# The mixing pipeline in another order, with identity products on TensorE in five of its waits

## The chip, the cores and the metric

The kernel runs on one core of one Trainium2 chip. The metric is the device time of one execution in microseconds. TensorE is called PE, VectorE DVE, ScalarE ACT, GpSimd POOL and SyncE SP. A stretch's granted clock is TensorE's clock as a share of 2.4 GHz; 0.50 is 1.2 GHz.

## The reference

Two layers over x of shape (2, 1024, 128). Each layer is a token mixer and a mixture of experts, each with a residual and a layer norm behind it. The change lies in the first mixer and in the first experts' weights. Cut to what matters:

```python
h = rmsnorm(x, ln1_w); sh = shift(h)                 # shift: by one token
k, v = mix(h, sh, mix_k) @ W_key, mix(h, sh, mix_v) @ W_value
r = sigmoid(mix(h, sh, mix_r) @ W_recept)
wkv = wkv_scan(k, v, -exp(time_decay), time_first)   # a recurrence over the tokens, per channel
x = x + (r * wkv) @ W_out
h = rmsnorm(x, ln2_w); sh = shift(h)
k2 = square(relu(mix(h, sh, mix_k2) @ W_key2))       # 128 -> 512
out = x + sigmoid(mix(h, sh, mix_r2) @ W_recept2) * (k2 @ W_value2)
x = layernorm(x0 + out)                              # then: top-2 routing, eight experts 128 -> 512 -> 128
```

The second layer (hashed attention, dense gated experts) follows and is not touched.

## The kernel before, in words

The 2048 tokens are taken in NC = 4 chunks of 512, two per sequence; four tiles of 128 tokens make a chunk. Every engine has its own instruction stream, written out by hand in `mixing` as a prologue, a loop over steps s = 0 to 3 and a tail; engines meet only in semaphores, and an engine works strictly in its written order. So a wait holds everything behind it on that engine. No planner sets the order.

The stations of a chunk c, with the function names of the code:

- ACT `first_squares`, POOL `rsqrt_of_squares(c, 0)` (two tiny instructions, L225 and L227), ACT `first_norm`, PE `turn_h` (four transposes into bank 0), ACT `take_h`: h transposed, hT(c).
- PE `kvr`: three products of 512 columns, each of two parts (now and before), into banks 1 to 3. ACT `exps`: two Exp of the first and a Tanh of the third.
- DVE `recurrence`: clip (L416), two products, two scans, den (L428), num (L430, which signals `num_ready`), RECIPROCAL (L432), product (L433), gate (L437, which signals `y_ready`).
- PE `out` (products with W_out, and with the identity to add x) into bank 4, ACT `take_out`, `second_squares`, POOL `rsqrt_of_squares(c, 1)`, ACT `second_norm`, PE `turn_h2` into bank 0, ACT `take_h2`: hT2(c). POOL `both` adds x and the new x (L237).
- DVE `mix`, PE `keys` (four products and the receptance, into banks 5 and 6 in turn), ACT `relu`, `square` on DVE and ACT, ACT `receptance`, PE `value` (32 instructions, bank 7), DVE `add` with the statistics, POOL `rsqrt_of_variance`, DVE `norm`.
- For the router: PE `turn_tokens` (bank 0), ACT `take_tokens` (xT in fp32, then xh in fp16), PE `logits`, ACT `take_logit`, DVE `low_tokens` (xl = xT − xh). With all logits there, `route` picks the two experts on DVE, and `experts` begins.

An fp32 product is two instructions in the trace, a transpose one.

Besides, the first experts' weights are split into an fp16 high part and an fp16 remainder, expert by expert: ACT `high_part` writes w0h = 256 raw, and POOL `low_part` scales raw in place (L70) and subtracts (L72) to w0l. In the code before POOL does this for all eight experts: expert 0 before the loop, 1 to 4 behind `num_ready` of steps 0 to 3, expert 5 behind the last squares, 6 and 7 behind the last norm. `clear` on POOL (three large memsets) follows, because its tiles share raw's memory.

The orders around the change, per step s. PE: value(s−2), [turn_tokens(s−3)], kvr(s+1), [logits(s−3)], turn_h(s+2), out(s), keys(s−1), turn_h2(s). ACT: first_squares(s+2), [tokens], exps(s+1), first_norm(s+2), take_h(s+2), high_part(s+1), take_out(s), two relus of s−1, second_squares(s), two relus, second_norm(s), square and receptance of s−1, take_h2(s). DVE: recurrence(s), mix(s−1), add(s−2), square(s−1), norm(s−2).

Of the kernel before, what the change touches and what calls it, by code (L numbers as in the profile page):

```python
# [6 lines left out]
ALU = mybir.AluOpType  # L7
# [59 lines left out]
def low_part(nc, pool, g, e):  # L67

    pool.wait_ge(g.w0h_ready, e + 1)
    nc.gpsimd.tensor_scalar(g.raw0[:, e, :], g.raw0[:, e, :], W_SCALE, 1.0, ALU.mult, ALU.mult).then_inc(g.raw0_scaled, 1)  # L70
    pool.wait_ge(g.raw0_scaled, e + 1)
    nc.gpsimd.tensor_tensor(g.w0l[:, e, :], g.raw0[:, e, :], g.w0h[:, e, :], ALU.subtract).then_inc(g.w0l_ready, 1)  # L72


def high_part(nc, act, g, e):
# [5 lines left out]
def mixing(nc, g, a, ctx, passing):  # L81
# [133 lines left out]
    def gpsimd(pool, tokens):  # L215
        nc.gpsimd.memset(g.ident[:, :], 0.0).then_inc(ident_ready, 1)
        pool.wait_ge(ident_ready, 1)
        nc.gpsimd.affine_select(out=g.ident[:, :], in_=g.ident[:, :], compare_op=ALU.not_equal, fill=1.0,
                                base=0, pattern=[[-1, P]], channel_multiplier=1).then_inc(ident_ready, 1)
        nc.gpsimd.memset(g.minus_half[:, :], -0.5).then_inc(ident_ready, 1)  # L220
        pool.wait_ge(ident_ready, 3)

        def rsqrt_of_squares(c, i, squares, done, n):
            pool.wait_ge(squares, TPC * (c + 1))
            nc.gpsimd.tensor_scalar(ms[:, i, tiles(c)], ss[:, i, tiles(c)], 1.0 / C, RMS_EPS, ALU.mult, ALU.add).then_inc(ms_ready, 1)  # L225
            pool.wait_ge(ms_ready, n)
            nc.gpsimd.tensor_tensor(rstd[:, i, tiles(c)], ms[:, i, tiles(c)], g.minus_half[:, 0:TPC], ALU.pow).then_inc(done, 1)  # L227

        def rsqrt_of_variance(c, n):
            pool.wait_ge(mv_ready, c + 1)  # L230
            nc.gpsimd.tensor_scalar(vare[:, c % 2, :], mv[:, c % 2, :, 1], 1.0, LN_EPS, ALU.mult, ALU.add).then_inc(ms_ready, 1)
            pool.wait_ge(ms_ready, n)
            nc.gpsimd.tensor_tensor(rs[:, c % 2, :], vare[:, c % 2, :], g.minus_half[:, 0:TPC], ALU.pow).then_inc(rs_ready, 1)

        def both(c):
            pool.wait_ge(hx2_ready, c + 1)
            nc.gpsimd.tensor_tensor(chunk(g.x1, c), chunk(g.x1, c), chunk(g.x0, c), ALU.add).then_inc(both_ready, 1)  # L237

        for c in range(2):
            rsqrt_of_squares(c, 0, ss_ready, rstd_ready, c + 1)  # L240
        tokens.gpsimd(pool)
        low_part(nc, pool, g, 0)
        n = 2
        for s in range(NC):
            if s + 2 < NC:
                n += 1
                rsqrt_of_squares(s + 2, 0, ss_ready, rstd_ready, n)
            pool.wait_ge(num_ready, s + 1)
            low_part(nc, pool, g, 1 + s)
            if s >= 1:  # L250
                both(s - 1)
            n += 1
            rsqrt_of_squares(s, 1, ss2_ready, rstd2_ready, n)
            if s >= 2:
                n += 1
                rsqrt_of_variance(s - 2, n)
        both(NC - 1)
        n += 1
        rsqrt_of_variance(2, n)
        pool.wait_ge(sq_ready, vector_squares(NC - 1))  # L260
        low_part(nc, pool, g, 5)
        n += 1
        rsqrt_of_variance(3, n)
        pool.wait_ge(normed, NC)
        low_part(nc, pool, g, 6)
        low_part(nc, pool, g, 7)

    def squares(act, src, i, done, c):
        for t in range(c * TPC, (c + 1) * TPC):
# [3 lines left out]
    def scalar(act, tokens):  # L273
# [83 lines left out]
        for s in range(NC):  # L357
            if s + 2 < NC:
                first_squares(s + 2)
            if s >= 3:  # L360
                tokens.take_tokens(act, s - 3)
                tokens.take_logit(act, s - 3)
            if s + 1 < NC:
                exps(s + 1)
            if s + 2 < NC:
                first_norm(s + 2)
                take_h(s + 2)
            high_part(nc, act, g, 1 + s)
            take_out(s)
            if s >= 1:  # L370
                relu(s - 1, (0, 1))
            second_squares(s)
            if s >= 1:
                relu(s - 1, (2, 3))
            second_norm(s)
            if s >= 1:
                square(s - 1)
                receptance(s - 1)
            take_h2(s)
        high_part(nc, act, g, 5)  # L380
        relu(3, range(HC))
        receptance(3)
        tokens.take_tokens(act, 1)
# [8 lines left out]
    def vector(dve, tokens):  # L392
# [107 lines left out]
        square(3)  # L500
        norm(2)
        tokens.low_tokens(dve, 1)
        add(3)
        tokens.low_tokens(dve, 2)
        norm(3)
        tokens.low_tokens(dve, 3)

    def tensor(pe, tokens):
# [27 lines left out]
        def out(c):  # L536
            if c == 0:
                pe.wait_ge(w_ready, 5)
            if c >= 1:
                pe.wait_ge(x1_ready, c)  # L540
            pe.wait_ge(y_ready, c + 1)
            for i in range(TPC):
                tok = slice(i * P, (i + 1) * P)
                nc.tensor.matmul(out_ps[:, tok], yT[:, c % 2, tok], w_o[:, :], start=True, stop=False)
                last = nc.tensor.matmul(out_ps[:, tok], g.ident[:, :], g.x0[:, c * TPC + i, :], start=False, stop=True)
            last.then_inc(out_ready, 1)

        def turn_h2(c):
            pe.wait_ge(hx2_ready, c + 1)
            pe.wait_ge(hT_ready, min(c + 3, NC))  # L550
            if c >= 1:
                pe.wait_ge(hT2_ready, c)
            if c >= 3:
                pe.wait_ge(tokens.logit_ready, c - 2)
            for i in range(TPC):
                last = nc.tensor.transpose(turn_ps[:, i * P:(i + 1) * P], hx2[:, c % 2, i, :], g.ident[:, :])
            last.then_inc(turned2, 1)
# [20 lines left out]
        def value(c):  # L578
# [7 lines left out]
                                            w_v2[:, k, :], start=(k == 0), stop=(k == HC - 1))  # L586
            last.then_inc(val_ready, 1)

        pe.wait_ge(ident_ready, 2)
        pe.wait_ge(rows_in, 16 * 10)  # L590
        nc.tensor.transpose(pb[:, 7, 0:NCOLS], rows[0:NCOLS, :], g.ident[0:NCOLS, 0:NCOLS]).then_inc(cols_turned, 1)
        turn_h(0)
        kvr(0)
        turn_h(1)
        for s in range(NC):
            if s >= 2:
                value(s - 2)
            if s >= 3:
                pe.wait_ge(hT2_ready, s)
                tokens.turn_tokens(pe, s - 3, normed)  # L600
            if s + 1 < NC:
                kvr(s + 1)
            if s >= 3:
                tokens.logits(pe, s - 3)
            if s + 2 < NC:
                turn_h(s + 2)
            out(s)
            if s >= 1:
                keys(s - 1)
            turn_h2(s)  # L610
        value(2)
        keys(3)
        pe.wait_ge(hT2_ready, NC)
        tokens.turn_tokens(pe, 1, normed)
        tokens.logits(pe, 1)
        value(3)
        tokens.turn_tokens(pe, 2, normed)
        tokens.logits(pe, 2)
        tokens.turn_tokens(pe, 3, normed)
        tokens.logits(pe, 3)  # L620

# [8 lines left out]
def route(nc, g, a, ctx):  # L630
# [29 lines left out]
    gT = xT[0:E, :]  # L660
    pb = g.pb
    turn_ps = pb[:, 0, :]
    logit_ps = pb[:, 0, 0:TPC * E].rearrange("p (t e) -> p t e", e=E)
    within_ps = pb[:, 5, 0:E * TOPK * NT]
    total_ps = pb[:, 5, 256:256 + E * TOPK * NT]

    w_in = sem("ro_w_in")
    turned = sem("ro_turned")
    xT_ready = sem("ro_xT_ready")
    xh_ready = sem("ro_xh_ready")  # L670
    logit_made = sem("ro_logit_made")
    stage.logit_ready = logit_ready = sem("ro_logit_ready")
    consts_ready = sem("ro_consts_ready")
# [91 lines left out]
    def turn_tokens(pe, c, normed):  # L765
        pe.wait_ge(normed, c + 1)
        if c >= 1:
            pe.wait_ge(logit_ready, c)
        for i in range(TPC):
            last = nc.tensor.transpose(turn_ps[:, i * P:(i + 1) * P], g.x0[:, c * TPC + i, :], g.ident[:, :])  # L770
        last.then_inc(turned, 1)

    def logits(pe, c):
        if c == 0:
            pe.wait_ge(w_in, 32)
        pe.wait_ge(xT_ready, c + 1)
        pe.wait_ge(xh_ready, c + 1)
        for i in range(TPC):
            t = c * TPC + i
            last = nc.tensor.matmul(logit_ps[:, i, :], xT[:, t * P:(t + 1) * P], w_g[:, :], start=True, stop=True)  # L780
        last.then_inc(logit_made, 1)
# [77 lines left out]
def experts(nc, g, a, ctx):  # L859
# [24 lines left out]
    def hidden_tensor(pe, q):  # L884
        c, e = q // E, q % E
        x = slice(c * CH, (c + 1) * CH)
        if c == 0:
            pe.wait_ge(g.w0l_ready, e + 1)
        for k in range(HC):
            n = q * HC + k  # L890
            if n >= RING:
# [90 lines left out]
def layer0_rest(nc, g, a, pj, pr):  # L982

    with ExitStack() as ctx:
# [39 lines left out]
        def _(dve):  # L1024
# [4 lines left out]
            def beside(dve, q, part):  # L1029
                ro.beside_vector(dve, q, part)  # L1030
                if part == 0:
                    return
                if q == 5:
                    pj.take_weights(dve, pb[:, 6, :], pb[:, 7, :])
                for c in range(CPB + 1):
# [377 lines left out]
def sides(nc, g, ctx):  # L1413
# [17 lines left out]

    def clear(pool):

        pool.wait_ge(g.w0l_ready, E)
        nc.gpsimd.memset(qs[:, :, :, :], 0.0).then_inc(cleared, 1)
        nc.gpsimd.memset(ks[:, :, :, :], 0.0).then_inc(cleared, 1)
        nc.gpsimd.memset(va[:, :, :, :, :], 0.0).then_inc(cleared, 1)
# [869 lines left out]
def globals_(nc, ctx, g):  # L2307
# [25 lines left out]
    g.calm = sb("calm", [P, 1])  # L2333
    g.raw0_scaled = sem("raw0_scaled")
    g.w0l_ready = sem("w0l_ready")
    g.w0h_ready = sem("w0h_ready")
    g.q = sb("q", [P, NG, GT, HPG, DH])
    g.v = sb("v", [P, NG, GT, HPG, DH])
# [64 lines left out]
```

## Time and profile before

| | us |
|---|---|
| median of 3 runs | 866.59 (865.44 to 867.87) |
| profiled execution | 866.72 |
| its span | 865.2 |
| PE, ACT, DVE, POOL busy | 763.4, 609.1, 541.6, 80.0 |
| mean granted clock | 0.961 |

The mixing pipeline fills the first 134 us, the routing some 13 more; the rest is the experts and the second layer. Times below count from the start of the span. In a timeline a row is an instruction or a run of like ones; in square brackets stands how long its engine was idle before it and what ended that.

### The profile page before, as it was taken

How to read it: one execution, taken by the hardware profiler on the slowest of the kernel's cores; microseconds unless marked ns; L12 is line 12 of the kernel's file. 1: busy time of each engine (PE TensorE's matmuls, PEld its weight loads, DVE VectorE, ACT ScalarE, POOL GpSimd, SP SyncE). 2: the span in 40 equal slices, each digit the busy share in tenths (PEclk: the TensorE clock that was granted, in tenths of full speed). 3: DMA queues.
4: the chain of work that ended last, by engine and by line, in shares of the span. 5: the costliest groups of instructions: out<-in, count | busy, mean ns of one | idle time of the engine just before them, and what ended most of it. 6: DMA issues, size and time to landing. Idle time of an engine off the chain costs nothing.

```text
span 865.2 us, 15245 instructions
## 1 busy us (share of the span) xinstructions
PE 763.4 (88%) x5339; PEld 382.9 (44%) x5339; DVE 541.6 (63%) x1143; ACT 609.1 (70%) x957; POOL 80.0 (9%) x87
## 2 busy tenths in 40 slices
PE   5578567999998988998986999989999999999996
PEld 2345454777776665232222223223444444444442
DVE  3967887677877885435463142434767777776675
ACT  5454435789897775999996999998565565565553
POOL 2433434000000000000000000000000000000000
PEclk9799797999999998999998999999999999999999
DMA  7100000000000002101110100000000000000000
GB/s 237 47 1 1 0 1 8 1 2 2 2 2 2 1 2 74 37 2 38 38 34 6 37 25 13 2 1 1 0 1 1 0 13 1 0 13 1 0 13 13
DMA packets 18107, 14.49 MB, mean 17 GB/s; under 512 B 1093, under 2 KB 14840, under 8 KB 18040
## 3 DMA queue, kind: packets, MB, share of 16 engines
q1 hardware_dynamic: 18040, 13.60, 5.1%
q8 instruction: 42, 0.69, 0.3%
q14 instruction: 25, 0.20, 0.1%
HBM read 12.55 MB, written 1.05 MB: 16 GB/s over the span
## 4 chain that ended last, share of the span: by engine, by line
PE 33%; ACT 14%; issue 10%; DVE 3%; POOL 0%; DVEq 0%; POOLq 0%; ACTq 0%
PE pb L2198 13%; ACT ex_scores L1724 13%; PE pb L2184 7%; PE pb L1862 6%; PE pb L1836 3%; PE pb L1464 2%; DVE fd_hl L2131 1%; PE pb L1820 1%; PE pb L1356 1%; DVE fd_stats L2018 0%; ACT ex_scores L2100 0%; DVE moe L2123 0%; DVE moe L2028 0%; DVE w1l L1753 0%; PE pb L2050 0%
## 5 line engine op out<-in xcount | busy, mean ns | idle before, releaser
L1724 ACT ACTIVATE ex_scores<-pb 128x1024 f32<-128x1024 f32 x256 | 239.2, 1060 | 20.7 <-PE pb L1836 18.6
L2100 ACT ACTIVATE ex_scores<-pb 128x512 f32<-128x512 f32 x128 | 76.5, 597 | 107.0 <-PE pb L2198 107.0
L1862 PE MATMUL pb<-ex_scores,va 128*32 128x512 f32 x1024 | 139.2, 618 | 0.4 <-ACT ex_scores L1724 0.4
L2138 DVE SCALAR_TENSOR_TENSOR ex_scores<-pb,ex_scores 128x512 f32<-128x512 f32 x128 | 88.5, 691 | 74.2 <-PE pb L2198 60.8
L933 ACT ACTIVATE h<-pb,cols 128x512 f32<-128x512 f32 x128 | 89.7, 701 | 39.6 <-issue 17.3
L951 DVE TENSOR_TENSOR hl<-h,hh 128x512 f16<-128x512 f32 x128 | 87.4, 706 | 32.8 <-ACT hh L934 31.9
L2198 PE MATMUL pb<-xl,w1h 128*128 128x512 f16 x256 | 97.0, 379 | 0.0
L2198 PE MATMUL pb<-xh,w1l 128*128 128x512 f16 x256 | 97.0, 379 | 0.0
L2198 PE MATMUL pb<-xh,w1h 128*128 128x512 f16 x256 | 97.0, 379 | 0.0
L908 PE MATMUL pb<-w0h,hh 128*128 128x128 f16 x512 | 90.5, 223 | 2.3 <-DVE hl L951 2.2
L1836 PE MATMUL pb<-qT,kT 32*128 32x512 f32 x512 | 66.8, 510 | 29.0 <-ACT ex_scores L1724 21.7
L908 PE MATMUL pb<-w0l,hh 128*128 128x128 f16 x512 | 90.5, 223 | 0.0
L908 PE MATMUL pb<-w0h,hl 128*128 128x128 f16 x512 | 90.5, 223 | 0.0
L934 ACT ACTIVATE hh<-pb,cols 128x512 f16<-128x512 f32 x128 | 90.2, 705 | 0.0
L2131 DVE TENSOR_TENSOR fd_hl<-ex_scores,fd_hh 128x512 f16<-128x512 f32 x128 | 87.2, 682 | 0.1
L2094 ACT ACTIVATE fd_hh<-ex_scores 128x512 f16<-128x512 f32 x128 | 79.6, 622 | 0.9 <-DVE ex_scores L2138 0.9
L1836 PEld LDWEIGHTS pb<-qT,kT 32*128 32x128 f32 x512 | 25.4, 187 | 107.5 <-ACT ex_scores L1724 83.5
L908 PEld LDWEIGHTS pb<-w0h,hh 128*128 128x128 f16 x512 | 51.2, 100 | 5.5 <-DVE hl L951 2.7
L908 PEld LDWEIGHTS pb<-w0l,hh 128*128 128x128 f16 x512 | 51.2, 100 | 3.0
L2184 PE MATMUL pb<-fd_hh,w1h 128*128 128x512 f16 x128 | 48.6, 380 | 3.5 <-DVE fd_hl L2131 3.1
L908 PEld LDWEIGHTS pb<-w0h,hl 128*128 128x128 f16 x512 | 51.2, 100 | 0.0
L895 PE MATMUL pb<-xh,w0h 128*128 128x512 f16 x128 | 49.5, 387 | 0.3 <-issue 0.3
(265 smaller groups left out, 1104.7 us busy)
## 6 DMA issues: line engine op xcount, KB each, us to landing
raw<-in_L_ffn_w_dram SPq DMA_DIRECT2D x16, 256.0 KB, 5.4
at_raw<-in_L_ffn_Wg_dram SPq DMA_DIRECT2D x8, 256.0 KB, 2.7
at_raw<-in_L_ffn_Wu_dram SPq DMA_DIRECT2D x8, 256.0 KB, 3.0
at_raw<-in_L_ffn_Wd_dram SPq DMA_DIRECT2D x8, 256.0 KB, 3.7
x<-in_L_attn_x_dram SPq DMA_DIRECT2D x4, 256.0 KB, 3.0
out_dram<-moe SPq DMA_DIRECT2D x4, 256.0 KB, 2.3
w_v<-in_L_attn_W_value_dram SPq DMA_DIRECT2D x1, 256.0 KB, 3.9
w_k<-in_L_attn_W_key_dram SPq DMA_DIRECT2D x1, 256.0 KB, 3.8
```

The source lines that it names most:

```text
L908: last = nc.tensor.matmul(out_bank(q)[:, tok], lhs[:, q % 2, k, tok], rhs[:, e, w2], start=(k == 0 and j == 0), stop=(k == HC - 1 and j == 2))
L933: nc.scalar.activation(h32[:, k, :], hid_bank(k), ACT.Relu, scale=1.0 / W_SCALE, bias=b1)
L934: nc.scalar.activation(hh[:, q % 2, k, :], hid_bank(k), ACT.Relu, scale=1.0 / W_SCALE, bias=b1).then_inc(hh_ready, 1)
L951: nc.vector.tensor_tensor(hl[:, q % 2, k, :], h32[:, k, :], hh[:, q % 2, k, :], ALU.subtract).then_inc(hl_ready, 1)
L1724: nc.scalar.activation(ex[:, u % EXB, 2 * pair:2 * pair + 2, :], slot(n), ACT.Exp).then_inc(exp_done, 1)
L1836: nc.tensor.matmul(slot(u * PAIRS + pair)[:, i, :], kT[part, G % 2, kt * P:(kt + 1) * P], qT[part, G % 2, half * CH:(half + 1) * CH], star ...
L1862: last = nc.tensor.matmul(pv_bank(half)[h * AUG:(h + 1) * AUG, :], va[:, G % 2, kt, h, :], ex[:, u % EXB, h, :], start=(kt == 0), stop=(kt ...
L2094: nc.scalar.activation(hh[:, k, :], h32[:, k % 2, :], ACT.Copy).then_inc(hh_ready, 1)
L2131: nc.vector.tensor_tensor(hl[:, k, :], h32[:, k % 2, :], hh[:, k, :], ALU.subtract).then_inc(hl_ready, 1)
L2138: nc.vector.scalar_tensor_tensor(out=h32[:, k % 2, :], in0=up_ps(k), scalar=1.0 / W_SCALE, in1=silu[:, k % 2, :], op0=ALU.mult, op1=ALU.mu ...
L2184: last = nc.tensor.matmul(sum_ps(c), w[:, bass.ds(e, 1), wd], h[:, k, :], start=False, stop=False, skip_group_check=True)
L2198: last = nc.tensor.matmul(ps, lhs[:, bass.ds(e, 1), w], rhs[:, x], start=(i == 0), stop=(i == 2))
```

## The change

POOL's `low_part` is now called for experts 0 to 3 only, expert s behind `num_ready` of step s. Experts 4 to 7 get their remainder on DVE in one instruction (`late_low_part`), three of them in the tail, and the last in the experts' second step. POOL takes the variance of chunk s−2 before the squares of chunk s. On ACT, `high_part` and `first_norm` come ahead of `exps`, and `take_h2(s−1)` is taken in step s instead of `take_h2(s)` at its end. On PE, `turn_h2(s−1)` stands behind kvr(s+1) of step s; the logits move to bank 4 and wait for xT alone, and bank 0 is given back as soon as xh is copied. `keep_busy(bank, n)` issues n products of the identity with itself, whose results nothing reads, at five places. Order per step on PE: value(s−2), kvr(s+1), turn_h2(s−1), turn_h(s+2), [8 identity products in step 0], [tokens, logits and 14 identity products in step 3], out(s), keys(s−1).

```diff
@@ -70,6 +70,13 @@
     nc.gpsimd.tensor_tensor(g.w0l[:, e, :], g.raw0[:, e, :], g.w0h[:, e, :], ALU.subtract).then_inc(g.w0l_ready, 1)
+def late_low_part(nc, dve, g, e):
+    dve.wait_ge(g.w0h_ready, e + 1)
+    nc.vector.scalar_tensor_tensor(out=g.w0l[:, e, :], in0=g.raw0[:, e, :], scalar=W_SCALE, in1=g.w0h[:, e, :],
+                                   op0=ALU.mult, op1=ALU.subtract).then_inc(g.late_w0l_ready, 1)
@@ -239,31 +246,25 @@
         tokens.gpsimd(pool)
-        low_part(nc, pool, g, 0)
         n = 2
             pool.wait_ge(num_ready, s + 1)
-            low_part(nc, pool, g, 1 + s)
+            low_part(nc, pool, g, s)
             if s >= 1:
                 both(s - 1)
-            n += 1
-            rsqrt_of_squares(s, 1, ss2_ready, rstd2_ready, n)
             if s >= 2:
                 rsqrt_of_variance(s - 2, n)
+            n += 1
+            rsqrt_of_squares(s, 1, ss2_ready, rstd2_ready, n)
         both(NC - 1)
         rsqrt_of_variance(2, n)
-        pool.wait_ge(sq_ready, vector_squares(NC - 1))
-        low_part(nc, pool, g, 5)
         n += 1
         rsqrt_of_variance(3, n)
-        pool.wait_ge(normed, NC)
-        low_part(nc, pool, g, 6)
-        low_part(nc, pool, g, 7)
@@ -357,15 +358,19 @@
                 first_squares(s + 2)
+            high_part(nc, act, g, 1 + s)
+            if s + 2 < NC:
+                first_norm(s + 2)
+            if s + 1 < NC:
+                exps(s + 1)
+            if s >= 1:
+                take_h2(s - 1)
+            if s + 2 < NC:
+                take_h(s + 2)
             if s >= 3:
                 tokens.take_logit(act, s - 3)
-            if s + 1 < NC:
-                exps(s + 1)
-            if s + 2 < NC:
-                first_norm(s + 2)
-                take_h(s + 2)
-            high_part(nc, act, g, 1 + s)
+                high_part(nc, act, g, 5)
             take_out(s)
@@ -376,8 +381,7 @@
                 receptance(s - 1)
-            take_h2(s)
-        high_part(nc, act, g, 5)
+        take_h2(3)
         relu(3, range(HC))
@@ -500,9 +504,12 @@
         tokens.low_tokens(dve, 1)
+        late_low_part(nc, dve, g, 4)
         add(3)
         tokens.low_tokens(dve, 2)
+        late_low_part(nc, dve, g, 5)
         norm(3)
+        late_low_part(nc, dve, g, 6)
         tokens.low_tokens(dve, 3)
@@ -538,6 +545,8 @@
                 pe.wait_ge(x1_ready, c)
+            if c >= 3:
+                pe.wait_ge(tokens.logit_ready, c - 2)
             pe.wait_ge(y_ready, c + 1)
@@ -551,7 +560,7 @@
             if c >= 3:
-                pe.wait_ge(tokens.logit_ready, c - 2)
+                pe.wait_ge(tokens.xh_ready, c - 2)
             for i in range(TPC):
@@ -586,36 +595,51 @@
+        def keep_busy(bank, n):
+            for i in range(n):
+                nc.tensor.matmul(pb[:, bank, 0:P], g.ident[:, :], g.ident[:, :], start=True, stop=True)
         pe.wait_ge(ident_ready, 2)
+        keep_busy(1, 9)
         pe.wait_ge(rows_in, 16 * 10)
         nc.tensor.transpose(pb[:, 7, 0:NCOLS], rows[0:NCOLS, :], g.ident[0:NCOLS, 0:NCOLS]).then_inc(cols_turned, 1)
+        keep_busy(1, 5)
         turn_h(0)
                 value(s - 2)
+            if s + 1 < NC:
+                kvr(s + 1)
+            if s >= 1:
+                turn_h2(s - 1)
+            if s + 2 < NC:
+                turn_h(s + 2)
+            if s == 0:
+                pe.wait_ge(g.cols_ready, 1)
+                keep_busy(7, 8)
             if s >= 3:
                 tokens.turn_tokens(pe, s - 3, normed)
-            if s + 1 < NC:
-                kvr(s + 1)
-            if s >= 3:
+                pe.wait_ge(x1_ready, s)
                 tokens.logits(pe, s - 3)
-            if s + 2 < NC:
-                turn_h(s + 2)
+                pe.wait_ge(ex_ready, 3 * NC)
+                keep_busy(1, 14)
             out(s)
                 keys(s - 1)
-            turn_h2(s)
+        turn_h2(3)
         value(2)
         tokens.turn_tokens(pe, 1, normed)
+        pe.wait_ge(x1_ready, NC)
         tokens.logits(pe, 1)
         tokens.logits(pe, 2)
+        keep_busy(1, 12)
         tokens.turn_tokens(pe, 3, normed)
@@ -660,14 +684,14 @@
     turn_ps = pb[:, 0, :]
-    logit_ps = pb[:, 0, 0:TPC * E].rearrange("p (t e) -> p t e", e=E)
+    logit_ps = pb[:, 4, 0:TPC * E].rearrange("p (t e) -> p t e", e=E)
     within_ps = pb[:, 5, 0:E * TOPK * NT]
     xT_ready = sem("ro_xT_ready")
-    xh_ready = sem("ro_xh_ready")
+    stage.xh_ready = xh_ready = sem("ro_xh_ready")
     logit_made = sem("ro_logit_made")
@@ -765,7 +789,7 @@
         if c >= 1:
-            pe.wait_ge(logit_ready, c)
+            pe.wait_ge(xh_ready, c)
         for i in range(TPC):
@@ -774,7 +798,8 @@
         pe.wait_ge(xT_ready, c + 1)
-        pe.wait_ge(xh_ready, c + 1)
+        if c >= 1:
+            pe.wait_ge(logit_ready, c)
         for i in range(TPC):
@@ -885,7 +910,10 @@
         if c == 0:
-            pe.wait_ge(g.w0l_ready, e + 1)
+            if e < NC:
+                pe.wait_ge(g.w0l_ready, e + 1)
+            else:
+                pe.wait_ge(g.late_w0l_ready, e + 1 - NC)
         for k in range(HC):
@@ -1030,6 +1058,8 @@
                     return
+                if q == 1:
+                    late_low_part(nc, dve, g, E - 1)
                 if q == 5:
@@ -1431,7 +1461,8 @@
-        pool.wait_ge(g.w0l_ready, E)
+        pool.wait_ge(g.w0l_ready, NC)
+        pool.wait_ge(g.late_w0l_ready, E - NC)
         nc.gpsimd.memset(qs[:, :, :, :], 0.0).then_inc(cleared, 1)
@@ -2333,6 +2364,7 @@
     g.w0l_ready = sem("w0l_ready")
+    g.late_w0l_ready = sem("late_w0l_ready")
     g.w0h_ready = sem("w0h_ready")
```

## Rows read from the trace of the kernel before

**Rows 1.** The page: span, and busy time of TensorE with its share.
```profile
span 865.2 us, 15245 instructions
...
PE 763.4 (88%) x5339; PEld 382.9 (44%) x5339; DVE 541.6 (63%) x1143; ACT 609.1 (70%) x957; POOL 80.0 (9%) x87
```

**Rows 2.** View by stretches: start:end, length, busy (count) per engine, granted clock, DMA.
```profile
81.90:112.00 30.10, 20.27 (x112) 16.31 (x112) 25.87 (x35) 10.87 (x26) 9.16 (x8) 0.79 0.00 1
...
101.10:128.70 27.60, 19.32 (x122) 14.21 (x120) 20.76 (x45) 14.00 (x32) 11.06 (x11) 0.99 0.00 1
...
147.40:347.00 199.60, 188.80 (x2025) 138.34 (x2029) 150.64 (x382) 154.28 (x259) 9.26 (x7) 0.97 0.03 9
```

**Rows 3.** View by lines and forms, 0 to 147 us: busy, mean ns, idle before.
```profile
L72 POOL TENSOR_TENSOR w0l<-raw,w0h 128x1024 f16<-128x1024 f32 x8 | 17.7, 2218 | 0.7
...
L432 DVE RECIPROCAL rden<-den 128x512 f32<-128x512 f32 x4 | 13.4, 3353 | 0.1
...
L237 POOL TENSOR_TENSOR x<-x 128x512 f32<-128x512 f32 x4 | 6.4, 1605 | 0.0
...
L556 PE MATMUL pb<-ident,moe 128*128 128x128 f32 x16 | 3.5, 360 | 11.1 <-ACT moe L330 11.1
```

**Rows 4.** Timeline of DVE: start us, length us, line, instruction, idle before.
```profile
20.78 1.39 DVE L428 SCALAR_TENSOR_TENSOR den<-bS,ex 128x512 f32<-128x512 f32 x1
22.20 2.50 DVE L430 TENSOR_TENSOR ektv<-ektv,aS 128x512 f32<-128x512 f32 x1
...
28.85 0.69 DVE L437 SCALAR_TENSOR_TENSOR moe<-ex,ektv 128x512 f32<-128x512 f32 x1
...
52.68 3.83 DVE L455 TENSOR_TENSOR q<-q 128x512 f32<-128x512 f32 x2 [8.42 <-ACT q L309]
56.43 0.68 DVE L416 TENSOR_SCALAR ex<-ex 128x1024 f32<-128x1024 f32 x1
...
61.84 0.69 DVE L430 TENSOR_TENSOR ektv<-ektv,aS 128x512 f32<-128x512 f32 x1
...
81.91 0.69 DVE L416 TENSOR_SCALAR ex<-ex 128x1024 f32<-128x1024 f32 x1
...
92.46 2.49 DVE L437 SCALAR_TENSOR_TENSOR moe<-ex,ektv 128x512 f32<-128x512 f32 x1
...
110.61 1.42 DVE L447 SCALAR_TENSOR_TENSOR ctx<-diff,cols,hT 128x512 f32<-128x512 f32 x2
...
133.82 0.29 DVE L728 TENSOR_REDUCE top<-logit 128x16 f32<-128x128 f32 x1 [0.73 <-ACT logit L709]
134.15 2.20 DVE L729 TENSOR_TENSOR tied<-logit,top 128x128 f32<-128x128 f32 x1
```

**Rows 5.** Timeline of POOL, beside the last RECIPROCAL of the recurrences.
```profile
90.85 1.05 POOL L70 TENSOR_SCALAR raw<-raw 128x1024 f32<-128x1024 f32 x1 [10.12 <-ACT w0h L78]
```

**Rows 6.** Timeline of PE (matmuls), same columns as rows 4.
```profile
12.05 1.91 PE L534 MATMUL pb<-hT,w_mix 128*128 128x512 f32 x2
...
49.13 0.39 PE L544 MATMUL pb<-w_o,moe 128*128 128x128 f32 x2
49.35 0.39 PE L545 MATMUL pb<-x,ident 128*128 128x128 f32 x2
...
60.48 5.34 PE L585 MATMUL pb<-w_v,q 128*128 128x128 f32 x32 [0.48 <-ACT q L314]
...
95.66 0.64 PE L545 MATMUL pb<-x,ident 128*128 128x128 f32 x2
96.09 0.63 PE L544 MATMUL pb<-w_o,moe 128*128 128x128 f32 x2
...
107.29 3.74 PE L585 MATMUL pb<-w_v,q 128*128 128x128 f32 x32
...
147.36 0.23 PE L908 MATMUL pb<-w0h,hh 128*128 128x128 f16 x1 [2.19 <-DVE hl L951]
```

**Rows 7.** Timeline of ACT: the copy of hT2(0).
```profile
39.97 0.69 ACT L337 ACTIVATE hT<-pb,cols 128x512 f32<-128x512 f32 x1 [1.21 <-PE pb L556]
```

## The prediction

> **What bounds the kernel now.** I read the page first. The span is 865.2 us and TensorE is busy for 88% of it [rows 1], but that average covers two different kernels. From 147.4 us on, where the experts run, PE is busy 188.8 of 199.6 us: TensorE is the bound there, and nothing that the change does in that stretch can shorten it. Before 147.4 us no engine is the bound: in the stretch 81.9 to 112.0 us the view by stretches shows PE busy 20.27 of 30.1 us (67%), DVE 25.87 (86%), ACT 10.87, and a granted clock of 0.79, that is, partly 1.2 instead of 2.4 GHz [rows 2]. So the first 147 us are a chain of waits across four engines, and the change is priced by walking that chain. The view by lines then gives the durations [rows 3], and the timelines of DVE, POOL, PE and ACT give the anchors: on DVE the start of each chunk's recurrence, 56.43 (chunk 2) and 81.91 us (chunk 3), the end of the last mix at 112.03, the start of the routing at 133.82 [rows 4]; on PE the first product of expert 0's second layer at 147.36 [rows 6]. The sum is the shift of that last anchor. Three things cost time in this chain:
>
> (a) POOL's subtraction for w0l blocks DVE. L428 takes 1.39 and L430 2.50 us beside POOL's pair of chunk 0, while L430 takes 0.69 alone; L437 takes 2.49 and L729 2.20 the same way [rows 4]. The long RECIPROCAL L432 keeps 3.35 us in all four chunks, and POOL's L70 that ran in its last half microsecond kept 1.05 [rows 3, 5].
> (b) PE waits in order. It stands 11.1 us in total before the four transposes L556 (turn_h2), in four waits [rows 3], and kvr, value and keys queue behind them.
> (c) After such waits the products run at half speed: a pair of L545 instructions takes 0.64 instead of 0.39 us busy, and a value(0) 5.34 instead of value(2)'s 3.74 [rows 6].
>
> **The change step by step, as times of the profiled execution.**
>
> *Start to y(1) (end of L437, 29.54 now).* The identity products (9 and 5 before kvr(0)) lie in waits for the row DMA and for POOL, so they cost nothing; if PE is late by the last of them, 0.2 us. No row shows such a product; L545 has its shape. Its two instructions start 0.22 us apart at full clock and 0.43 at half (pairs start at 49.13 and 49.35, at half clock at 95.66 and 96.09 [rows 6]), so 14 are 3.1 to 6.0 us. If they lift the clock, kvr(0) (at half clock a pair of L534 is busy 1.91 us, the next starting 1.7 later [rows 6]) is some 1.2 us shorter; what DVE gets of that is the 0.33 us that L419 waits and about 0.4 from the first transposes; bounds 0 and 0.7, I take 0.7, because PE would have been active nearly without a break from 1.6 us on. POOL now subtracts for expert s only when num_ready(s+1) fires, just as the RECIPROCAL starts: L70 plus L72 are 1.05 + 2.22 = 3.3 us against 3.35. The 0.70 and 1.81 of L428 and L430 go: 2.5. y(1) at 26.4.
>
> *The Trainium skill* (SBUF — State Buffer, "SBUF: two separate sides") says that DVE and GpSimd take one port pair as an exclusive lock, and that a DVE instruction needs it with two SBUF inputs or in a 2-port mode. Row (a) agrees for the first; whether a RECIPROCAL is in the second no row settles for L72, and by that reading the sum would be the one of the first rival below.
>
> *Step 0 to the start of recurrence(2).* out(0) follows 8 identity products (1.8 us, done by 24.3, hidden) and runs at full clock: 16 instructions at 0.11 instead of 0.21 us, 1.7 saved; it ends at 28.3. second_norm(0) moves by the same 5 us to 32.5, and kvr(2) starts at 28.3 because turn_h2(0) no longer stands before it. But ACT now has between second_norm(0) and take_h2(0): 16 instructions of squares and their POOL root (3.6), high_part (1.05, beside the root), first_norm (1.25), exps (1.7). hT2(0) is ready near 40.7, and its copy starts at 39.97 now [rows 7]: no gain there, and PE stands some 6 us before turn_h(3), so turn_h(3) and out(1) run at half clock (1.1 + 3.4). out(1) still begins at 41.9 instead of 49.13 [rows 6], since kvr(2) and hx(3) are done. keys(0) starts at 45.3, the relus end at 48.0, and DVE's squares no longer meet POOL's w0l pair (two now take 3.83 instead of 1.4 [rows 4]). recurrence(2) starts at 48.7 instead of 56.43. Bounds 46.7 (full clock) and 49.5.
>
> *Step 2.* The new collision: POOL's both(s-1) (L237, 1.6 us [rows 3]) now comes right behind L72, at the end of the RECIPROCAL, and stops L433 for up to 1.6 us, where it used to meet the squares. Recurrence 11.0 + 1.6 puts y(3) at 60.8. hT2(1) is later: ACT's squares release value(0) at 53.9, then 3.7 (5.3 at half clock), kvr(3) 5.2, turn_h2(1) and the copy 1.4: 64.2 to 65.8. Then mix 2.2, add 2.75, square(1) 1.3, norm with POOL's root 1.7: recurrence(3) at 72.1 to 73.7; I take 72.9, against 81.91 [rows 4]: 9.0 gained.
>
> *Step 3.* Recurrence 11.0 + 1.1 collision: y(4) at 85.0. The 14 identity products end near 85 to 86 and can hold out(3) back by 0.9 us; they buy out(3) and the first keys(2) at full clock (1.7 + 1.3; the old out(3) ran at half clock, [rows 6]). The stretch of L433, L437 and L443 now (1.8 for L437 [rows 4], 1.2 for the others) goes. keys(2) at 87.8, relus and squares to 93.8, norm(1) 1.1, low_tokens 0.7, then mix(3), which waits for turn_h2(3): end at 98.9 instead of 112.03 [rows 4], 13.1 gained.
>
> *Tail.* From the end of mix(3) to the routing it is 21.8 us now [rows 4]. Removed: logits no longer wait for xh (2 times 0.5 on the path), the last transposes and logits run at full clock after 12 identity products (0.5 + 0.85; these lie in the wait for norm(3), 2.7 us against about 4). Added on DVE: three late subtractions. No row shows this one with 1024 columns; a one-input L416 of that size takes 0.68 [rows 4] and two of 512 columns 1.38; I take 1.3, the upper end, since it reads two tensors. The one for expert 4 lies before add(3), which waits for value(3); expert 5's lies in POOL's root of rs(4); expert 6's in the wait for logits(3). If this cover were gone, 3.9 us. Tail 19.5: routing starts at 118.4.
>
> *Routing and first expert.* 13.5 us now; L729's 2.20 becomes 0.29, since POOL has no pair left there; 0.1 comes from the count products at full clock. 11.5: the anchor moves from 147.36 to 129.9, 17.4 us earlier. The fourth late subtraction at q = 1 lies in the slack of DVE, whose 150.6 busy of 199.6 us [rows 2] leaves room; POOL's clears move behind it, and their users come only at the third group of experts.
>
> **Sum.** The profiled execution took 866.72 us (span 865.2 and 1.5 around it), 0.1 above the median 866.59. 866.7 − 17.4 = 849.3.
>
> **Rivals.** *1. The RECIPROCAL does not cover L72.* Then L433 waits in chunks 0, 2 and 3 for 2.1 us each more. For it: every other DVE instruction beside L72 was stopped. Against: L70 and L432 ran side by side unstretched [rows 3, 5]. Time: 849.3 + 6.3 = 856.
>
> *2. The identity products do not hold the clock.* The waits before turn_h(3), value(0) and value(1) remain without filling, and if those at the start, step 0 and step 3 have no effect either, 0.7 + 1.7 + 3.0 + 1.4 come back, and value(0) and value(1) pay 1.6: near 858. For it: PE fell to half clock with work on both sides of its gaps (granted 0.79 in 81.9 to 112.0). Against: between 101.1 and 128.7 us the granted clock was 0.99 although PE was busy only 19.32 of 27.6 us [rows 2].
>
> *3. Slower.* One mechanism: PE's new order puts value(s−2) and kvr(s+1) ahead of turn_h2(s−1), so hT2, mix, keys and the squares wait for them; at half clock a step of PE is kvr 12 × 0.85 + value 32 × 0.21 + keys 8.5 + out 3.4 + transposes 2 = 30.8 us against the present period of 81.91 − 56.43 = 25.5 [rows 4]. Three steps give +16, less the 4 of (a) that still go: 879. It decides once PE is at half clock for most of 40 to 112 us. Against: at full clock the same work is 15.4, and value(0), which began at half clock, did not stay there: 5.34 us is less than 32 × 0.21 = 6.7 [rows 6].
>
> *4. No change.* The gain of steps 0 to 3 is eaten by take_h2(0), which is no earlier, and the tail is limited elsewhere: within 2.6 us of 866.6.
>
> **Chances.** Forecast 0.72 (its own range 844 to 855); rival 1 0.12; rival 2 0.06; all waits warm, with recurrence(2) at 46.7 and recurrence(3) at its lower end (near 842) 0.03; rival 4 0.03; slower 0.04. 0.3% is 2.6 us, about what a measurement here can tell from nothing. Faster 0.93, same 0.03, slower 0.04. The range is 842 to 858: it takes in rivals 1 and 2.
>
> **What would show it.** L430 at 0.69 and y(1) near 26.4 with L72 inside L432; L433 at about 2.2 in chunks 2 and 3; kvr(2) directly behind out(0); 6 us of PE idle before turn_h(3); recurrence starts near 48.7 and 72.9; routing near 118.4; out_tensor(0) near 129.9, and the rest of the span shifted as a block. The prediction is wrong if that block is not shifted whole, if L72 is stretched beside the RECIPROCAL, or if the half-clock stretches come before value(2) and keys(3) too.

## The result, and the profile after

The changed kernel takes 853.85 us in the median of four runs (850.98 to 854.63), the kernel before 866.08 beside it: a ratio of 0.985, with a 95% interval of 0.982 to 0.988. That is 12.2 us faster, where 17.4 was forecast. Five later runs gave 853.42 (ratio 0.984). The profiled execution is the fastest of its four, 850.98 us with a span of 849.5, so its trace shows 15.7 us of gain and not 12.2; how far single executions differ is seen below.

The page and the view by stretches of the changed kernel, to be held against [rows 1, 2]:

```profile
span 849.5 us, 15431 instructions
...
PE 765.1 (90%) x5435; PEld 390.5 (46%) x5435; DVE 531.5 (63%) x1147; ACT 608.7 (72%) x957; POOL 64.9 (8%) x79
```

```profile
81.90:112.00 30.10, 26.64 (x168) 21.20 (x168) 21.67 (x48) 14.10 (x32) 5.85 (x8) 0.94 0.00 1
...
133.80:147.40 13.60, 13.18 (x127) 11.27 (x128) 7.45 (x14) 9.11 (x16) 0.00 (x0) 0.77 0.00 1
```

In 81.9 to 112.0 us PE is busy 26.64 instead of 20.27 us and its granted clock is 0.94 instead of 0.79. But part of that work is identity products, the chain stands some 10 us earlier in it than before, and from 133.8 us on, where the first expert now stands, the clock is 0.77.

DVE's timeline answers to [rows 4]. The line numbers have moved: recurrence L420 to L441 (was L416 to L437), mix L451 (L447), routing from L752 (L728).

```profile
19.74 0.69 DVE L432 SCALAR_TENSOR_TENSOR den<-bS,ex 128x512 f32<-128x512 f32 x1
20.46 0.69 DVE L434 TENSOR_TENSOR ektv<-ektv,aS 128x512 f32<-128x512 f32 x1
21.19 3.35 DVE L436 RECIPROCAL rden<-den 128x512 f32<-128x512 f32 x1
24.58 0.69 DVE L437 TENSOR_TENSOR ektv<-ektv,rden 128x512 f32<-128x512 f32 x1
25.30 0.69 DVE L441 SCALAR_TENSOR_TENSOR moe<-ex,ektv 128x512 f32<-128x512 f32 x1
...
47.88 0.69 DVE L420 TENSOR_SCALAR ex<-ex 128x1024 f32<-128x1024 f32 x1
...
57.40 1.70 DVE L437 TENSOR_TENSOR ektv<-ektv,rden 128x512 f32<-128x512 f32 x1
...
71.28 0.69 DVE L420 TENSOR_SCALAR ex<-ex 128x1024 f32<-128x1024 f32 x1
...
82.54 0.69 DVE L441 SCALAR_TENSOR_TENSOR moe<-ex,ektv 128x512 f32<-128x512 f32 x1
...
97.87 1.42 DVE L451 SCALAR_TENSOR_TENSOR ctx<-diff,cols,hT 128x512 f32<-128x512 f32 x2
...
115.10 1.22 DVE L78 SCALAR_TENSOR_TENSOR w0l<-raw,w0h 128x1024 f16<-128x1024 f32 x1
...
121.94 0.29 DVE L752 TENSOR_REDUCE top<-logit 128x16 f32<-128x128 f32 x1 [1.05 <-ACT logit L733]
122.26 0.29 DVE L753 TENSOR_TENSOR tied<-logit,top 128x128 f32<-128x128 f32 x1
...
127.75 0.69 DVE L768 TENSOR_TENSOR_SCAN upto<-resets,pb 128x256 f32<-128x256 f32 x1 [1.82 <-PE pb L816]
```

The stalls of den, num and the routing are gone (0.69 where 1.39 and 2.50 stood, 0.29 for 2.20). The product behind the RECIPROCAL takes 1.70 in chunk 2: that is the new collision. The starts of recurrence(2) and (3) moved by 8.55 and 10.63 us, the routing by 11.9.

POOL's timeline shows both sides of the collision, and one that was not foreseen: the root L240 at 1.86 us, beside the late subtraction L78 on DVE.

```profile
22.41 2.13 POOL L72 TENSOR_TENSOR w0l<-raw,w0h 128x1024 f16<-128x1024 f32 x1
...
57.29 1.26 POOL L244 TENSOR_TENSOR x<-x 128x512 f32<-128x512 f32 x1
...
115.31 1.86 POOL L240 TENSOR_TENSOR rs<-vare,minus_half 128x4 f32<-128x4 f32 x1
```

PE's timeline, against [rows 6] (L600 are the identity products, L553 out, L579 keys, L594 value, L805 the logits, L936 the first expert's second layer):

```profile
40.69 1.08 PE L524 MATMUL pb<-ident,hx 128*128 128x128 f32 x4 [6.31 <-ACT hT L338]
...
74.50 5.44 PE L594 MATMUL pb<-w_v,v 128*128 128x128 f32 x32 [3.29 <-ACT v L315]
...
83.48 3.37 PE L600 MATMUL pb<-ident 128*128 128x128 f32 x28
86.68 0.39 PE L553 MATMUL pb<-w_o,moe 128*128 128x128 f32 x2
...
88.47 3.69 PE L579 MATMUL pb<-ctx,w_k 128*128 128x512 f32 x8
...
95.96 5.20 PE L594 MATMUL pb<-w_v,q 128*128 128x128 f32 x32
...
119.73 1.87 PE L805 MATMUL pb<-w_g,xT 128*128 128x8 f32 x8 [0.69 <-ACT xT L728]
...
134.22 0.29 PE L936 MATMUL pb<-w0h,hh 128*128 128x128 f16 x1 [2.19 <-DVE hl L979]
```

y(4) is there at 83.23 (82.54 + 0.69), but out(3) starts at 86.68, when the last of the 14 identity products is through. value(1), value(2) and the last logits run at half clock, wholly or in part.

### The profile page after: what moved, and what is told of

The parts are those of the page before. It is cut to its first block, busy times and chain, and to the rows that moved or that the text cites. A ratio compares the mean times of both kernels' runs of the same rounds, so it can differ in the third digit from the quotient of the medians.

```text
span 849.5 us, 15431 instructions
## 1 busy us (share of the span) xinstructions
PE 765.1 (90%) x5435; PEld 390.5 (46%) x5435; DVE 531.5 (63%) x1147; ACT 608.7 (72%) x957; POOL 64.9 (8%) x79
## 4 chain that ended last, share of the span: by engine, by line
PE 33%; ACT 14%; issue 10%; DVE 3%; POOL 0%; DVEq 0%; POOLq 0%; ACTq 0%
ACT ex_scores L1755 14%; PE pb L2229 14%; PE pb L2215 7%; PE pb L1893 6%; PE pb L1867 3%; PE pb L1495 2%; DVE fd_hl L2162 1%; PE pb L1851 1%; PE pb L1386 1%; DVE fd_stats L2049 0%; ACT ex_scores L2131 0%; DVE moe L2154 0%; DVE moe L2059 0%; DVE w1l L1784 0%; DVE x L1778 0%
## 5 line engine op out<-in xcount | busy, mean ns | idle before, releaser
L961 ACT ACTIVATE h<-pb,cols 128x512 f32<-128x512 f32 x128 | 89.6, 700 | 34.8 <-issue 17.4
L936 PE MATMUL pb<-w0h,hh 128*128 128x128 f16 x512 | 89.7, 222 | 2.2 <-DVE hl L979 2.2
L936 PE MATMUL pb<-w0h,hl 128*128 128x128 f16 x512 | 89.7, 222 | 0.0
L936 PE MATMUL pb<-w0l,hh 128*128 128x128 f16 x512 | 89.7, 222 | 0.0
L936 PEld LDWEIGHTS pb<-w0h,hh 128*128 128x128 f16 x512 | 50.9, 99 | 5.5 <-DVE hl L979 2.7
L936 PEld LDWEIGHTS pb<-w0l,hh 128*128 128x128 f16 x512 | 50.9, 99 | 3.0
L2215 PE MATMUL pb<-fd_hh,w1h 128*128 128x512 f16 x128 | 48.7, 380 | 3.5 <-DVE fd_hl L2162 3.1
L936 PEld LDWEIGHTS pb<-w0h,hl 128*128 128x128 f16 x512 | 51.0, 100 | 0.0
```

The costliest lines, as they stand in the source:

```text
L936: last = nc.tensor.matmul(out_bank(q)[:, tok], lhs[:, q % 2, k, tok], rhs[:, e, w2], start=(k == 0 and j == 0), stop=(k == HC - 1 and j == 2))
L961: nc.scalar.activation(h32[:, k, :], hid_bank(k), ACT.Relu, scale=1.0 / W_SCALE, bias=b1)
L2215: last = nc.tensor.matmul(sum_ps(c), w[:, bass.ds(e, 1), wd], h[:, k, :], start=False, stop=False, skip_group_check=True)
```

## The experiments

Each kernel was timed beside the kernel before, whose median lay between 866.7 and 867.5; ratios are to that, so ratios of different rows compare better than medians. The last column is the start of the routing in each kernel's own profile (133.82 before).

| kernel | median us | ratio (95% interval) | routing |
|---|---|---|---|
| changed, again | 853.42 | 0.984 (0.982 to 0.986) | 124.25 |
| no identity products | 854.13 | 0.986 (0.984 to 0.987) | 121.57 |
| identity products only | 865.47 | 0.9975 (0.996 to 0.999) | 131.13 |
| split only | 857.09 | 0.988 (0.987 to 0.990) | 125.27 |
| order only | 856.36 | 0.988 (0.986 to 0.990) | 125.93 |
| order and products, old split | 859.80 | 0.990 (0.988 to 0.992) | 127.78 |
| without the 14 | 850.42 | 0.980 (0.979 to 0.982) | 120.80 |
| 26 before turn_h(3) | 850.78 | 0.980 (0.979 to 0.982) | 122.72 |
| expert 5 behind norm(3) | 852.99 | 0.984 (0.983 to 0.985) | 120.56 |
| longer filling in the tail | 854.41 | 0.984 (0.983 to 0.985) | 124.00 |
| four edits | 847.66 | 0.977 (0.976 to 0.979) | 119.76 |
| four edits, value filled | 846.81 | 0.977 (0.976 to 0.978) | 116.46 |

**The changed kernel again.** No edit.

> The changed kernel itself, beside the next three. Theory A (its time depends on where its half-clock stretches fall, and single executions spread over 4 us): a median between 852 and 855 us, as in its first four runs. Rival (the earlier median was high by chance): 850 to 851.5.

Five runs from 851.31 to 855.85, with mean granted clocks from 0.964 to 0.970, the faster ones higher. Its routing starts at 124.25 and in the first profile at 121.94, with one and the same program. So a profile of a single execution is worth some 2 us either way, and a place is trusted below only by intervals within one trace.

**The three parts, one by one.**

```diff
-        keep_busy(1, 9)
...
-                keep_busy(1, 14)
...
-        keep_busy(1, 12)
```

> The changed kernel without any of its 48 identity products. Theory A (the new order and the moved split carry the change, the clock little): 855 to 858 us; y(1) 0.5 later, out(0) and out(1) at half clock (1.7 each at most), but out(3) begins up to 3.4 us earlier, since 14 products stood before it. Theory B (the identity products carry most of the gain): 861 us or more, and the granted clock over the first 134 us falls from 0.92 to below 0.85. Theory C (they buy nothing, or cost): 853 or less.

854.13 lies between the ranges of theories A and C, 0.9 us below A's; theory B is out, and the granted clock of the first 134 us is 0.90 against 0.92. By the ratios (0.986 against 0.985 and 0.984) the identity products together are worth 0.7 to 1.5 us, with intervals that overlap. DVE's timeline and one row of PE without them:

```profile
24.94 1.63 DVE L437 TENSOR_TENSOR ektv<-ektv,rden 128x512 f32<-128x512 f32 x1
...
26.60 0.69 DVE L441 SCALAR_TENSOR_TENSOR moe<-ex,ektv 128x512 f32<-128x512 f32 x1
...
49.47 0.69 DVE L420 TENSOR_SCALAR ex<-ex 128x1024 f32<-128x1024 f32 x1
...
72.87 0.69 DVE L420 TENSOR_SCALAR ex<-ex 128x1024 f32<-128x1024 f32 x1
...
84.12 0.69 DVE L441 SCALAR_TENSOR_TENSOR moe<-ex,ektv 128x512 f32<-128x512 f32 x1
```

```profile
85.70 0.46 PE L553 MATMUL pb<-w_o,moe 128*128 128x128 f32 x2 [0.48 <-ACT logit L728]
```

y(1) is 1.3 later than in the first profile with them. Most of that is not PE's clock: a root of POOL ended at 22.79 here instead of 21.30, so L72 ended at 26.02, 1.1 us behind the RECIPROCAL, and L437 took 1.63 for 0.69. Recurrence(2) and (3) are 1.6 later than in the first profile, but 0.5 later and 0.8 earlier than in the second (48.96 and 73.69), so no gain up to there is clear of the spread. Out(3) starts 0.9 after y(4), with the 14 products 3.45 in both profiles: of these 3.45 the products make 2.6.

The same products in the old order:

```diff
         pe.wait_ge(ident_ready, 2)
+        keep_busy(1, 9)
...
         tokens.logits(pe, 2)
+        keep_busy(1, 12)
```

> The kernel before, with the same identity products at the same five places of its own order and nothing else. Theory A: 863 to 866 us, since most waits that lose the clock (before turn_h2 and value) have no filling. Theory B: 856 to 860.

A ratio of 0.9975, about 2 us: theory A. Two of its twelve runs took 859.7 and 859.9 us, the others 864.6 to 866.9; the profile is of one of the others, so what the two did differently is not shown. Theory B, that they carry the gain, falls with both runs.

The split alone, and the order alone, both against the kernel before:

```diff
-            low_part(nc, pool, g, 1 + s)
+            low_part(nc, pool, g, s)
...
+        late_low_part(nc, dve, g, 4)
```

> The kernel before with only the split of w0l moved: POOL for experts 0 to 3 behind num_ready, DVE for 4 to 7. Theory A: the stalls of L428 and L430 (2.5), of L424 in chunk 1 (1.5), of L437 and its neighbours in chunk 3 (3.0, less 1.0 for L237 behind the pair) and of L729 (1.9) go: 858 to 861 us. Rival (DVE is not on the path in this order, PE is): 864 to 867, only L729's 1.9 gained.

```diff
-            turn_h2(s)
+            if s >= 1:
+                turn_h2(s - 1)
```

> The kernel before with the new order of products and norms alone: all eight parts of w0l on POOL as before, no identity products. With the runs of the split alone (857.1) and of the split and the order (854.1) it closes the table. Theory A (order and split take the same waits away, in part): 860 to 863 us. The prediction's walk, which gave the order most of the gain: 855 to 858.

857.1 and 856.4: 9.6 and 11.0 us, each more than theory A gave it, and together (854.13) 12.5, far less than their sum of 20.6. Theory A's range for the order was wrong. DVE's anchors with the split only:

```profile
50.89 0.69 DVE L417 TENSOR_SCALAR ex<-ex 128x1024 f32<-128x1024 f32 x1
...
74.34 0.69 DVE L417 TENSOR_SCALAR ex<-ex 128x1024 f32<-128x1024 f32 x1
...
85.58 0.69 DVE L438 SCALAR_TENSOR_TENSOR moe<-ex,ektv 128x512 f32<-128x512 f32 x1
...
125.27 0.28 DVE L732 TENSOR_REDUCE top<-logit 128x16 f32<-128x128 f32 x1 [1.60 <-ACT logit L713]
```

and with the order only:

```profile
21.92 2.50 DVE L440 TENSOR_TENSOR ektv<-ektv,aS 128x512 f32<-128x512 f32 x1
...
53.01 0.69 DVE L426 TENSOR_SCALAR ex<-ex 128x1024 f32<-128x1024 f32 x1
...
78.99 0.69 DVE L426 TENSOR_SCALAR ex<-ex 128x1024 f32<-128x1024 f32 x1
...
90.25 0.69 DVE L447 SCALAR_TENSOR_TENSOR moe<-ex,ektv 128x512 f32<-128x512 f32 x1
...
125.93 0.29 DVE L750 TENSOR_REDUCE top<-logit 128x16 f32<-128x128 f32 x1 [0.18 <-ACT logit L731]
```

Up to recurrence(3) the split alone gains 7.6 us (81.91 − 74.34), the order alone 2.9, both 9.0 (72.87). From there to the routing, 51.9 us before, the split alone gains 1.0, the order alone 5.0, both 3.2. So the parts overlap in both stretches, by 1.5 and 2.8 us. Rows show where: each alone takes the same stalls of DVE away. In the line numbers of before: the scan L424 of chunk 1 takes 2.83 us before and 1.28 or 1.29 with the split, with the order and with both. In chunk 3 the product, the gate and the diff behind the RECIPROCAL (L433, L437, L443) take 5.12 us together before, with this last one,

```profile
94.99 1.64 DVE L443 TENSOR_TENSOR diff<-hT 128x512 f32<-128x512 f32 x1
```

and 3.06 with the split, 3.08 with the order and 3.08 with both. There POOL's pair began at 90.85 before, near the end of the RECIPROCAL, as it waited for high_part; with the split it takes an expert whose high part is long there, with the order high_part comes earlier, and in both it begins just behind the RECIPROCAL's start. Without the split the stalled num (2.50) is there again.

```diff
-            low_part(nc, pool, g, s)
+            low_part(nc, pool, g, 1 + s)
...
-        late_low_part(nc, dve, g, 4)
```

> The changed kernel with all eight parts of w0l on POOL at the places of before (expert 0 ahead of the loop, 5 to 7 in the tail). Theory A: chunk 0 loses 2.5 again, chunk 3 1 to 2, the routing 1.9: 859 to 861 us. Rival (the order alone makes the gain): 853 to 855.

859.8, as theory A has it, but perhaps for another reason in part: with the same order and split and no identity products it was 856.4. That is 1.7 us by the ratios (0.990 against 0.988), with intervals that overlap. PE shows the 14 products in the way of an out(3) whose y(4) was ready at 90.38 (89.69 + 0.69):

```profile
91.53 3.37 PE L603 MATMUL pb<-ident 128*128 128x128 f32 x28
94.73 0.39 PE L556 MATMUL pb<-w_o,moe 128*128 128x128 f32 x2
```

**The changed kernel's weak places, one edit each.**

```diff
-                pe.wait_ge(ex_ready, 3 * NC)
-                keep_busy(1, 14)
```

> The changed kernel without the 14 identity products before out(3). In its profile out(3) starts at 86.68 us, 3.4 after y(4) at 83.23, just when the products end. Theory A (they hold a ready product back and give less): out(3) starts near 83.4, the last mix ends 1.7 to 3.3 us earlier, 851 to 852.5 us. Theory B (they pay for themselves in clock): out(3) and keys(2) run at half clock, the last mix no earlier, 853.5 to 855 us.

850.42, 0.6 below theory A's range. The place is only half as expected: from recurrence(3) to the end of the last mix it is 27.0 us (73.50 to 100.53) against 28.0 and 28.1 in the two profiles with the 14, so 1.0. Out(3) starts 0.7 after y(4) instead of 3.45, but then half of it and the start of keys(2) run at half clock, as theory B had it: out(3) takes 2.67 us instead of 1.79 up to keys(2), and keys(2) 4.55 instead of 3.69. So 2.7 gained and 1.7 given back make the 1.0. From the last mix to the routing it is 20.3 against 22.7 and 22.5. There value(2) is back at 3.74 us and the last logits at 1.06. Why the clock held there is not shown.

```profile
73.50 0.69 DVE L420 TENSOR_SCALAR ex<-ex 128x1024 f32<-128x1024 f32 x1
...
99.11 1.42 DVE L451 SCALAR_TENSOR_TENSOR ctx<-diff,cols,hT 128x512 f32<-128x512 f32 x2
...
120.80 0.29 DVE L750 TENSOR_REDUCE top<-logit 128x16 f32<-128x128 f32 x1 [0.23 <-ACT logit L731]
```

```profile
87.57 0.63 PE L554 MATMUL pb<-x,ident 128*128 128x128 f32 x2
...
88.85 4.55 PE L579 MATMUL pb<-ctx,w_k 128*128 128x512 f32 x8
```

By the ratios (0.980 against 0.986 without any product, intervals apart) the products at the other four places win some 4.7 us, and the 14 give back 3 to 4 of them.

```diff
+            if s == 1:
+                keep_busy(7, 26)
             if s + 2 < NC:
                 turn_h(s + 2)
```

> The changed kernel with 26 more identity products in the longest wait of PE that has none, the 6.3 us before turn_h(3). Theory A (half clock behind that wait is on the path): turn_h(3) and out(1) at full clock, recurrence(2) 1.5 to 1.9 us earlier and the routing with it: 851.5 to 852.5 us. Theory B (what comes earlier there waits later): recurrence(2) earlier but the routing within 0.7 us of the changed kernel, 853 to 855 us.

850.78, by the time theory A and 0.7 below its range; by the profile theory B: recurrence(2) starts at 47.04, 0.8 and 1.9 earlier than in the two profiles without the edit, then value(0) falls to half clock (5.44) and the routing starts at 122.72. The profile does not show where the time went; that stays open.

```diff
-        late_low_part(nc, dve, g, 5)
         norm(3)
+        late_low_part(nc, dve, g, 5)
```

> The changed kernel with the late subtraction for expert 5 on DVE moved from ahead of norm(3) to behind it. In its profile POOL's root of rs(4) takes 2.63 us beside it, against 1.8 before, and norm(3) starts at 117.21. Theory A (DVE holds POOL up there): the root at 1.8, norm(3) 0.8 to 0.9 earlier, 853 us. Theory B (the root is not slowed by that instruction): norm(3) no earlier, 854 us or, with three instructions now behind norm(3), 854.5.

The root:

```profile
115.04 1.01 POOL L240 TENSOR_TENSOR rs<-vare,minus_half 128x4 f32<-128x4 f32 x1
```

1.01 for 1.86: theory A. From the start of value(3) to norm(3) it is 8.56 instead of 9.42 us. The time, 852.99, agrees but lies within the noise. The Trainium skill (SBUF — State Buffer, "SBUF: two separate sides") says that whichever of the two engines starts first keeps the port pair for the whole instruction; here DVE was first and POOL waited, 0.85 us.

```diff
-        keep_busy(1, 12)
+        keep_busy(1, 20)
         tokens.turn_tokens(pe, 3, normed)
+        keep_busy(1, 3)
         tokens.logits(pe, 3)
```

> The changed kernel with 20 instead of 12 identity products before turn_tokens(3) and 3 more behind it. In its profile the clock falls there: the last logits take 1.87 instead of 1.03 us, expert 0's first layer runs at half clock and holds the count products 1 us back, and its second layer begins at half clock (some 2.7 us). Theory A (the filling was too short): all three go, 849.5 to 851 us. Theory B (the clock falls all the same, the last products only stand in the way): 853.5 to 855 us.

```profile
122.61 1.06 PE L806 MATMUL pb<-w_g,xT 128*128 128x8 f32 x8
...
135.62 0.28 PE L937 MATMUL pb<-w0h,hh 128*128 128x128 f16 x1 [2.19 <-DVE hl L980]
```

The last logits take 1.06 again, and from the start of value(3) to the first expert's second layer it is 24.95 instead of 26.43 us; that layer still begins at half clock. The time did not fall (854.41, in theory B's range). Neither theory is settled: a gain of 1.5 in one trace, none in the median.

**Put together.** The four edits above, with 16 instead of 20 products before turn_tokens(3):

> The changed kernel with four edits: no 14 products before out(3), 26 before turn_h(3), the late subtraction for expert 5 behind norm(3), 16 products before turn_tokens(3) and 3 behind it. Theory A (the gains lie in different places and add: about 3, 1.5, 0.9 and 1): 846.5 to 849.5 us. Rival (they trade one half-clock stretch for another): 850 to 852, no better than the first or second edit alone.

847.66, theory A. And with value(0) and value(1) filled:

```diff
+            if c < 2:
+                keep_busy(7, 8)
             pe.wait_ge(sq_ready, vector_squares(c))
```

> As the kernel with the four edits, and 8 more identity products in each of the waits before value(0) and value(1) (2.0 and 3.3 us idle in the changed kernel's profile, value(1) then at 5.44 us instead of 3.8). Theory A (value(0) and value(1) are on the path): both at 3.8 us, 1.5 to 2 us faster than without them. Rival (PE gets them in its way or DVE is later anyway): within 0.7 us of it.

```profile
70.50 0.69 DVE L420 TENSOR_SCALAR ex<-ex 128x1024 f32<-128x1024 f32 x1
...
116.46 0.28 DVE L755 TENSOR_REDUCE top<-logit 128x16 f32<-128x128 f32 x1
```

846.81, the fastest kernel here: 0.977 of before, and 0.7% below the changed kernel. In its profile all four value blocks take 3.7 to 3.8 us and the routing starts 3.3 earlier than with the four edits; in the median it is 0.85 faster, with intervals that overlap. That this last edit gains is not shown by the times; that the five edits together beat the changed kernel is.

## Why the prediction was right, and where not

*Start to y(1).* 26.4 forecast, 25.99 measured. L72 ran inside the RECIPROCAL, 2.13 beside 3.35 us, neither stretched; rival 1 is out. But that L72 ends inside it depends on when POOL gets to it: without the identity products it ended 1.1 us behind.

*Step 0 to recurrence(2).* 48.7 and 47.88. PE's wait before turn_h(3) was forecast at some 6 us and is 6.31.

*Step 2.* 72.9 and 71.28. The collision costs 1.0 (1.70 for 0.69), not 1.6, as L244 takes 1.26 there. The forecast of y(3) was also added up wrong: 48.7 + 11.0 + 1.6 is 61.3 and not 60.8. No later term uses it; y(3) came at 59.82.

*Step 3.* 98.9 and 99.29 for the last mix, with two errors that cancel: y(4) came 1.8 early, but out(3) started 3.45 behind it where the prediction had 0.9. By the run without the 14, they make 2.7 of that and give 1.7 back in clock.

*Tail.* This is the term that was mis-sized: 19.5 forecast, 22.65 measured (99.29 to 121.94), 3.15 of the 4.3 us by which the first expert's second layer came later than forecast. value(2) at 5.20 instead of 3.74 is 1.5; the root of rs(4), held up by the late subtraction for expert 5, 0.85; the last logits at half clock 0.8. The prediction called the 12 products cover enough and the late subtractions free; the second was refuted by moving one, the first by the rows above.

*Routing and first expert.* 11.5 and 12.28 us: L729's stall went as forecast, but expert 0's first layer at half clock stood before the count products (1.82 us of wait for 1.14). Then the second layer began at half clock, which the sum did not hold.

*The rest.* "Shifted as a block" was not so: the lead over the kernel before is 13.1 us at the start of that layer, 11.1 behind it, 15.7 at the end of the profiled execution. Most of the rise lies in two stretches of unchanged work, where the same DVE instructions lie 18.6 us apart before and 17.0 now, and 5.6 and 3.4. In both the clock fell before:

```profile
280.00:290.00 10.00, 10.00 (x95) 7.22 (x94) 6.05 (x19) 6.37 (x11) 0.54 (x1) 0.89 0.01 2
...
320.00:330.00 10.00, 7.96 (x70) 6.48 (x71) 6.78 (x19) 4.68 (x9) 0.00 (x0) 0.83 0.01 2
```

The changed kernel's stayed at 1.00 in every ten microseconds from 250 to 320 us, with most of its second stretch in this one:

```profile
310.00:320.00 10.00, 9.94 (x135) 8.25 (x134) 7.28 (x17) 4.73 (x8) 0.00 (x0) 1.00 0.01 2
```

Why it held there is not shown. In the second profile of the changed kernel the lead also grows, from 11.0 us to 12.6. So part of the measured gain is luck for the prediction, which held the rest of the span fixed.

*Signs.* Of its signs of being wrong one came out, the block that was not shifted whole, and one in part: half clock reached value(2), but not keys(3). The 849.3 were 4.5 us too low, inside the forecast's own range.

So rival 2 was partly right and had the price wrong: the products do not hold the clock in the tail of the two profiles of the changed kernel, and as a whole they buy next to nothing, but the kernel does not need them for its gain. The prediction's reason for the gain, stalls of DVE gone and PE's waits shortened, is what the split and the order show; that each alone brings three quarters of it or more, because both remove the same stalls, the walk did not see, since it priced only the two together.

## What to carry to other kernels

Filling a wait of TensorE paid here where the fill ended before the operand came (26 products before turn_h(3)); 14 products that ended 3.4 us behind the operand cost most of what the fillings at the other places won. In a chain over four engines two edits that each take 10 us can take 12 together, when they remove the same stalls by different means, so each is run alone before either is credited. And before an elementwise instruction is moved from POOL to DVE, look at which small POOL instruction on the path runs beside its new place.

## What was not expected of the hardware

One program's runs span 851.31 to 855.85 us with granted clocks of 0.964 to 0.970 on average, and its two profiles show value(0) at 3.81 and 5.15 us. A DVE instruction of 1.22 us that reads two tensors holds up a POOL instruction of 128x4 elements by 0.85 us (1.86 for 1.01). And a RECIPROCAL of 3.35 us runs beside a POOL subtraction without either losing time.
